# Audio tower on one core: a prologue with bias flips moved, unread TensorE products added and the first affine moved from GpSimd to VectorE

**Profile.** The page is one execution under the profiler, slowest core; times in us unless marked ns, Lnnn a source line. Parts: engine busy times, 40 slices in busy tenths (PEclk is TensorE's granted clock), DMA queues, the critical chain, the costliest instruction groups (busy, mean ns, idle before and its releaser), DMA issues. The chain is left out here.

```text
span 712.2 us, 14833 instructions
## 1 busy us (share of the span) xinstructions
PE 603.5 (85%) x5185; PEld 463.7 (65%) x5185; DVE 581.5 (82%) x964; ACT 443.1 (62%) x652; POOL 182.6 (26%) x229
## 2 busy tenths in 40 slices
PE   3589999999999999999999876999999900058997
PEld 2466888988888888988887652445433300028997
DVE  7527899999999999999999985887679996995442
ACT  1435576566765676565765544445799958948771
POOL 5311232223321332123322010000167723840000
PEclk9779999999999999999999977999999955579999
DMA  6432244414442244413443102000244154401442
GB/s 195 139 52 31 23 69 69 50 37 49 66 67 37 30 66 66 63 28 43 68 61 49 57 30 90 0 1 1 87 175 173 46 217 155 164 0 46 137 141 87
DMA packets 39719, 52.83 MB, mean 74 GB/s; under 512 B 6493, under 2 KB 32285, under 8 KB 39677
## 3 DMA queue, kind: packets, MB, share of 16 engines
q1 hardware_dynamic: 38524, 51.49, 32.3%
q10 hardware_dynamic: 1152, 0.79, 0.4%
HBM read 22.74 MB, written 16.81 MB: 56 GB/s over the span
## 5 line engine op out<-in xcount | busy, mean ns | idle before, releaser
L904 ACT ACTIVATE pt<-sbr 126x504 f32<-126x504 f32 x192 | 111.9, 617 | 35.9 <-PE ps L710 22.6
L816 DVE TENSOR_TENSOR sbr<-ps,biasT 126x504 f32<-126x504 f32 x192 | 119.9, 674 | 14.5 <-PE ps L691 14.4
L828 DVE TENSOR_REDUCE mx<-ps 126x2 f32<-126x504 f32 (+1 forms) x192 | 121.4, 674 | 12.3 <-PE ps L673 12.1
L670 PE MATMUL ps<-biasN,antib 126*126 126x504 bf16 x192 | 74.3, 387 | 2.8 <-DMA k_st<-kl 2.7
L978 POOL TENSOR_TENSOR ve<-mv,epsc 126x2 f32<-126x2 f32 x32 | 6.3, 195 | 263.9 <-DVE mv L849 263.9
L673 PE MATMUL ps<-k_st,q_st 65*126 65x252 f16 (+1 forms) x512 | 73.8, 245 | 0.0
L673 PEld LDWEIGHTS ps<-k_st,q_st 65*126 65x126 f16 x512 | 59.7, 137 | 17.3 <-issue 2.4
L1180 PE MATMUL ps<-x2t,wgT 128*128 128x504 f16 x288 | 64.5, 383 | 4.0 <-DVE x2t L1355 3.3
L1180 PE MATMUL ps<-x2t,wuT 128*128 128x504 f16 x288 | 63.4, 376 | 4.2 <-ACT raws L1582 4.2
L691 PE MATMUL ps<-q_st,k_st 66*126 66x252 f16 (+1 forms) x512 | 64.3, 248 | 1.7 <-DVE sbr L816 1.3
L1535 PE MATMUL ps<-wdT,raws 128*126 128x256 f16 x480 | 63.1, 273 | 1.0 <-DVE raws L1477 1.0
(11 more groups left out here) (208 smaller groups left out, 1445.2 us busy)
## 6 DMA issues: line engine op xcount, KB each, us to landing
up_raw<-raws SPq DMA_DIRECT2D x11, 756.0 KB, 3.2
x2t<-up_raw SPq DMA_DIRECT2D x6, 756.0 KB, 6.5
q_st<-qh SPq DMA_DIRECT2D x32, 128.0 KB, 3.9
k_st<-kh SPq DMA_DIRECT2D x32, 128.0 KB, 5.1
res<-hall SPq DMA_DIRECT2D x16, 252.0 KB
x2t<-res SPq DMA_DIRECT2D x16, 252.0 KB
out<-x2t SPq DMA_DIRECT2D x16, 252.0 KB
raws<-up_raw SPq DMA_DIRECT2D x5, 756.0 KB, 4.4
```

The costliest lines, as they stand in the source:

```text
L670: nc.tensor.matmul(dst, antib[0:TT], biasN[0:TT, heads[0]:heads[-1] + 1, N - w:N], start=True, stop=True)
L816: nc.vector.tensor_tensor(sbr[0:TT, n % 4].rearrange("p (h w) -> p h w", w=w), ps[0:TT, score_bank[name, n], 0:2 * N].rearrange("p (h w) - ...
L828: nc.vector.tensor_reduce(mx[0:TT, half, first:first + 2 * len(heads) - 1:2], ps[0:TT, score_bank[name, n], 0:2 * N].rearrange("p (h w) -> ...
L904: nc.scalar.activation(pt[0:TT, n // 3 % 2, n % 3], sbr[0:TT, n % 4], ACT.Exp).then_inc(S["exp_r"], 1)
```

**Old kernel.**

| what | value |
|---|---|
| runs | 713.15, 715.6, 717.41 us |
| profiled execution | 714.07 us, span 712.2 us |
| TensorE busy | 603.5 us, 85% |
| VectorE busy | 581.5 us, 82% |
| ScalarE busy | 443.1 us, 62% |
| VectorE addition 126x504 float32 (L816) | 674 ns each |
| low halves of the convolution's weights written | 12.79 us, for 1.80 us |
| first product of the first convolution (L616) | 17.92 us |
| start to start of its products | about 0.21 us until 22.8 us, about 0.11 us after it |

**Task.**

```python
# x: (16, 256, 128) -> h: (16, 252, 256)
win = x[:, idx, :].reshape(B, Tp, 5 * D)                      # 5 frames beside each other
h = relu(einsum('btk,ok->bto', win, W) + b)
h = gamma * (h - running_mean) * rsqrt(running_var + EPS) + beta
# attention, 16 heads of 16, on layernorm(h)
sim = einsum('bhid,bhjd->bhij', q, k) * scale + bias          # bias[h, i, j] = rel_emb[bucket(j - i), h]
sim = where(causal, -max, sim);  attn = softmax(sim)
h = h + (attn @ v) @ Wo + bo
# gated feed-forward, 256 -> 768 -> 256, on layernorm(h), with quantised weights and activations
h = h + ffn(layernorm(h))
```

**Patch.** Five things change, all in the prologue. The eight bias flips stood one behind each of P1[0] to P1[7] of step -1; four now stand behind batch 0's keys, two behind its values, and one each behind P1[0] and P1[1]. TensorE gets 40, 26 and 16 products of 256 columns, which nothing reads, in step -2. The transposes that spread the largest square weight over the partitions stand behind the first half of the first convolution and no longer ahead of it. The weights wk and wv are split behind the first relu, where wk stood ahead of it and wv behind it already. The multiplication and addition behind batch 0's relu go from GpSimd to VectorE.

```diff
-            lo_of(dve, len(banks) + 1)                       # end of dve_first
-            for j in range(2):                               # end of act_first
-                hi_of(act, len(banks) + j)
+            hi_of(act, len(banks))
-            spread(pe, 1, 5, 5, 0)                           # end of pe_first
...
-        FF_DVE = {(-2, ("stats", 2)): [("wlo", 0, 2)], (-1, P1[2]): [("wlo", 0, 3)],
+        FF_DVE = {(-2, ("stats", 2)): [("wlo", 0, 1), ("wlo", 0, 2)], (-1, P1[2]): [("wlo", 0, 3)],
...
-        FF_ACT = {(-2, ("relu", 2)): [("whi", 0, 2)], (-1, ("relu", 2)): [("whi", 0, 3)],
-                  (-1, ("va", 1)): [("flipT", 0, i) for i in range(4)],
-                  (-1, ("xh", 3)): [("flipT", 0, i) for i in range(4, 8)],
+        FF_ACT = {(-2, ("relu", 2)): [("whi", 0, 1), ("whi", 0, 2)], (-1, ("relu", 2)): [("whi", 0, 3)],
+                  (-1, ("kh", 1)): [("flipT", 0, i) for i in range(4)],
+                  (-1, ("va", 1)): [("flipT", 0, i) for i in (4, 5)],
+                  (-1, ("xh", 3)): [("flipT", 0, i) for i in (6, 7)],
...
-        for i in range(8):
-            FF_PE[-1, P1[i]] = [("flip", 0, i)]
+        FF_PE[-1, ("k", 1, 1)] = [("flip", 0, i) for i in range(4)]
+        FF_PE[-1, ("v", 1, 1)] = [("flip", 0, i) for i in (4, 5)]
+        for i in range(2):
+            FF_PE[-1, P1[i]] = [("flip", 0, 6 + i)]
+        FF_PE[-2, ("conv", 2, 2)] = [("wspread", 0, 0)]
+        FF_PE[-2, ("conv", 2, 5)] = [("unread", 0, 40)]
+        FF_PE[-2, ("xT", 3, 0)] = [("unread", 0, 26)]
+        FF_PE[-2, ("xnT", 2, 0)] = [("unread", 0, 16)]
...
+                elif name == "unread":
+                    for i in range(part):
+                        nc.tensor.matmul(ps[0:TT, 3, 0:256], wcT[:, 0, 0, 0:TT], wcT[:, 0, 0:2, 0:128], start=True,
+                                         stop=True)
+                elif name == "wspread":
+                    spread(pe, 1, 5, 5, 0)
...
                 elif name == "flip":
+                    pe.wait_ge(S["wall"], 2)
...
+                    if name == "stats" and isinstance(c, int) and c == 0:
+                        wait(dve, "relu_r", 1)
+                        wait(dve, "vec_ready", 5)
+                        affine(nc.vector, dve, 0)
...
+        def affine(vec, eng, c):
+            vec.tensor_tensor(h[0:TT], h[0:TT], bc[0:TT, 1:2, :].broadcast_to([TT, 2, C]), ALU.mult
+                              ).then_inc(S["v1_r"], 1)
+            wait(eng, "v1_r", c + 1)
+            vec.tensor_tensor(h[0:TT], h[0:TT], bc[0:TT, 2:3, :].broadcast_to([TT, 2, C]), ALU.add
+                              ).then_inc(S["h_r"], 1)
...
-                wait(pool, "relu_r", c + 1)                  # and the two gpsimd operations behind it
+                if not (isinstance(c, int) and c == 0):
+                    wait(pool, "relu_r", c + 1)
+                    affine(nc.gpsimd, pool, c)
```

More of the change, by code:

```diff
@@ L97, in audio_tower @@
         amax_x = sb("amax_x", [128, B])
-        names = """nhalf_set ff_in0 ff_in1 ff_in2 biasN_in cw_in w_loaded wspread ff_in ffT_ps ff_hi ff_lo consts wamax wall wpow winv_s wdq_s wdq_i wdq_w wT_ps wT_hi wT_lo wabs lines_ps lines_sb
+        names = """nhalf_set ff_in0 ff_in1 ff_in2 first_in cw_in w_loaded wspread ff_in ffT_ps ff_hi ff_lo consts wamax wall wpow winv_s wdq_s wdq_i wdq_w wT_ps wT_hi wT_lo wabs lines_ps lines_sb
             lines_dram bias_in flipT_ps biasT_r vec_ready rstd_ps cbx_r vec_in ident anti_in var_in pool_init dve_init
@@ L341, in sp_first @@
             sp.wait_ge(S["lines_dram"], 32)
-            sp.dma_start(biasN[0:TT], bass.AP(line_n, 0, [[1, TT], [LINE, H], [1, N]])).then_inc(S["biasN_in"], 16)
+            sp.dma_start(biasN[0:TT], bass.AP(line_n, 0, [[1, TT], [LINE, H], [1, N]])).then_inc(S["first_in"], 16)
             sp.dma_start(flipT[0:TT], bass.AP(line_t, 0, [[1, TT], [LINE, H], [1, N]])).then_inc(S["bias_in"], 16)
@@ L663, in pe_step @@
                             wait(pe, "dve_init", INIT)
-                            wait(pe, "biasN_in", 16)
+                            wait(pe, "first_in", 16)
                         wait(pe, "stack_in", 96 * (c + 1))
@@ L990, in pool_step @@
                 c = b + 2
-                wait(pool, "relu_r", c + 1)
[L992 to L996, removed]
+                if not (isinstance(c, int) and c == 0):
+                    wait(pool, "relu_r", c + 1)
+                    affine(nc.gpsimd, pool, c)
             if runs(b, 2):
```

**After the run.** Run time stayed within half a per cent, down by 0.33%.

The changed kernel takes 712.55 us (median of 13 runs, 709.86 to 715.36) against 715.32 us before (13 runs, 711.83 to 717.41). The ratio is 0.9967, 95% interval 0.9952 to 0.9982: 2.4 us faster (0.0033 of 715.32), between 1.3 and 3.4 us. Ratios and intervals in this text are taken over all runs of both kernels, so they need not be the ratio of the two medians, which lie 2.8 us apart here. A second set of 12 runs gave 713.42 us against 715.4 us, ratio 0.9966, interval 0.9951 to 0.9982.

A forecast was written before the change was run, and what follows sets the result against it. Until P2 at 63.06 us the kernel is a chain of single steps, so P2's start counts: P1 near 45.8 us, then some 11 us paced by VectorE, P2 near 58.5 us; 715.6 - 4.5 is 711.1 us, range 708.5 to 714.3 us.

The forecast's parts named there:

- P1 is paced by the flips before and by VectorE after: First score pass of batch 0: one flip per piece before; with two left, VectorE paces it, some 11 us against 16 us.
- The forecast time of P2, 58.5 us: First P2 piece of batch 0: starts near 58.5 us against 63.06 us before, 4.5 us gained.
- P1's start: First P1 piece: about 45.8 us against 47.13 us, bound by TensorE and no longer by the keys' DMA.
- the forecast 32.2 us: Batch 0's queries: start near 32.2 us against 33.99 us, with the unread products delaying the transposes by about 1 us.
- the path to the first relu gains 2 us at relu and 2.6 us at the normalised input `xn`: Prologue: relu near 22 us against 24.05 us; of 3.3 us gained at h, about 2.6 are kept.
- The affine: Multiplication and addition behind batch 0's relu: about 1.3 us on VectorE (two of 0.67 us) against 2.6 us on GpSimd.
- The wait that was forecast to set it: ScalarE ahead of batch 0's normalisation: it first copies batch 1's transposed input, which lands only at 26.4 us.
- the unread products hold the clock: TensorE, queries and keys: 24 products need 2.7 us at full clock, against about 5 us at 0.51.
- the lead at P2 reaches the end whole: From P2 to the end: no later work changes, so 4.5 us sooner at P2 is 4.5 us off the whole.
- every idle stretch of TensorE ahead of P2 as free: P1 to P2: VectorE's work alone was counted, some 11 us, with no clock fall in the sum.
- The strongest way to a slower kernel: TensorE: clock falls despite the products, transposes held until 32.6 us, flips take double, P1 near 53 us: 717 us.

**Why the prediction was right in its range and wrong in its sum.**

The forecast was 711.1 us, 4.5 us faster, range 708.5 to 714.3 us. Measured: 712.55 us, ratio 0.9967, 2.4 us faster. The way and the range were right, the size was nearly twice too large, and the account of which part earns it was wrong. P1 and P2 below are the first and the second score pass of batch 0, a flip is one of the eight TensorE products that make the transposed bias, and unread products are those that nothing reads.

**The main cause of the gain is the move of the flips out of the first score pass.** With the flips alone moved the kernel before became faster, ratio 0.9974 (0.9958 to 0.999); with them put back and all other parts kept, the gain was gone, 1.0007 (0.9978 to 1.0035), an interval that just touches the changed kernel's (0.9952 to 0.9982). Before, a flip stood behind each of the first eight P1 pieces, 1.89 us for the first and 1.01 to 1.06 us for the others, and P1 to P2 took 15.9 us. Moved behind the keys and values, six of them run ahead of P1, mostly in time in which TensorE would wait for the keys' DMA (3.29 us of waiting in the run with the flips put back), and P1 to P2 took 12.3 us and 10.7 us in the two traces of the changed kernel. The step that P1 is paced by the flips before and by VectorE after was right. How much of the gain comes this way no trace shows cleanly: in the one with the flips alone moved P2 starts only 0.4 us sooner, and that execution was the tenth fastest of its 12.

**The forecast time of P2, 58.5 us, was met at 58.56 us by luck.** Its own terms, P1 at 45.8 us and some 11 us of VectorE's work, give 56.8 us; 1.7 us more were in the sum without a source. The changed kernel's second trace, in which the clock stayed at 1.00, has P1 at 45.72 us and P2 at 56.41 us. In the first the clock fell, which the forecast did not have, and that took about as much as the 1.7 us. P1's start came right by luck too: the queries began 0.9 and 1.4 us after the forecast 32.2 us, and the flips, the convolution and the values ahead of P1 took less than was added for them (10.05 us from the last key product to P1, in place of 10.9 us).

**That the path to the first relu gains 2 us at relu and 2.6 us at the normalised input `xn` failed.** The first product of the convolution came at 15.59 us, 2.3 us sooner, but relu only at 23.78 us, against 24.05 us; in the second trace, where the convolution's weights landed 0.5 us sooner than in the first, relu came at 23.04 us. The forecast missed that the spread of the square weights now waits in TensorE's order behind half the convolution (19.49 and 19.21 us, against 17.01 us before), that the high halves of wq wait for it (22.14 and 21.41 us, against 19.89 us), and that relu stands behind them on ScalarE. The affine did shrink as forecast, to 0.67 and 0.69 us on VectorE. Still xn came at 30.18 and 28.92 us in the two traces, against 30.15 us. The wait that was forecast to set it, ScalarE's copy of the next batch's input, was not the last one: ScalarE then stood still 1.33 and 0.98 us for `nb`, which GpSimd writes. And of a lead at xn little is left at the queries, because VectorE writes `xl`, for which TensorE waits, behind the low halves of wv: 28.92 us at xn became 33.07 us at the queries, and 30.04 us with this whole path put back became 33.43 us. With the path put back the ratio was 0.994 (0.992 to 0.9961): it earns nothing that shows.

**That the unread products hold the clock was right; that this is worth time was not shown.** The granted clock was 1.00 from 35 to 40 us, not 0.51, and 24 products took 2.6 us, not 5. The Trainium skill, "TensorE: Matmul & The Clock Gate", Part 1, says that the default state is throttled and that activity releases it. The rows agree, with 0.50 to 0.57 from 30 to 40 us without the products and 1.00 with them. But without the products the kernel gave 0.996 and 0.9975, no less of a gain than with them. Its two traces start P2 at 62.00 and 61.76 us, 3.2 us or more behind the changed kernel's 58.56 us, and end sooner than its first. Which executions were profiled is part of this (without the products the seventh fastest of 10 and the tenth of 12, for the kernel before one 1.2 us under its median); whether it is all stays open.

**The step that failed in the sum is that the lead at P2 reaches the end whole.** P2 did start 4.5 us sooner in the first trace, and 6.65 us sooner in the second, but from there to the end the changed kernel took 654.8 and 651.6 us, against 649.1 us before. Of these 5.7 and 2.5 us, 5.0 and 1.3 us lie in the stretch from GpSimd's last write of `hall`, at the end of the attention part, to the first reduction of the gate values: 73.9 and 70.1 us against 68.9 us. The clock was 0.72, 0.57 and 0.50 in three windows of this stretch in the first trace. In six of the eight traces of other variants it took 68.5 to 68.8 us, and 69.9 us in two. With unread products in that stretch of both kernels they differ by 3.7 us and not 2.4 us, but the intervals overlap and the clock still fell in the kernel before, so how much a usual execution loses there stays open.

**The forecast also took every idle stretch of TensorE ahead of P2 as free.** With the flips gone P1 has a gap: TensorE has done seven pieces and stands still for 2.8 us, because the transpose of the maxima needs six reductions, and VectorE splits wo, takes batch 1's statistics and writes its `xl` between them. Behind it the clock fell to 0.50 in six of the seven traces with moved flips and the gap left as it is. Where it did not fall, P1 to P2 took 10.7 us; where it fell, 12.3 us in the same kernel and 13.2 us in the five others. With 24 unread products in the gap the clock stayed at 1.00, P1 to P2 took 10.7 us, P2 started at 56.28 us, and the kernel took 708.9 us against 713.88 us, ratio 0.9928 (0.9909 to 0.9947). That is 2.7 us more than the change gained (0.0038 of 714), and is the one filling of a gap whose worth the times show.

The strongest way to a slower kernel that the forecast named was a fall of the clock at the transposes and the early flips. It fell later, behind a gap that the change itself opened, and cost 1.6 us on the way from P1 to P2 in the changed kernel's first trace (12.3 against 10.7 us) instead of turning the result.

**What to carry to other kernels.**

Work moved out of a paced loop leaves a gap on the engine it left; look at how long that gap is and what the granted clock does behind it, before counting the move as pure gain. An early stage that starts sooner by some time need not end the kernel sooner by as much: read the lead again at each later landmark. Fill with unread products the gap that stands ahead of the critical stage, and test each filling by itself by its times: here 24 in the right gap gained 2.7 us, and 82 in others gained nothing that could be measured. When several parts come in one change, run it with each part undone, since the trace of one execution can be off by more than the whole gain.

**What the runs showed that was not expected.**

Two executions of the same changed kernel, the slowest of one set of runs and the fastest of another, differed by 5.4 us in span (713.4 and 708.0 us). Of this 2.15 us lay ahead of the first P2 piece and 3.8 us in the stretch before the feed-forward part (73.9 against 70.1 us), less 0.5 us the other way between them and at the end. The Trainium skill, "TensorE: Matmul & The Clock Gate", Part 1, says that the activity monitor is free-running and does not reset when a kernel starts. The traces fit this: the same instructions met the clock's falls at other places, once with 0.89 and once with 1.00 from 46 to 62 us. But the DMA of the weights also landed at another time in each (0.5 us apart), so they do not single it out.

Holding the clock is not always worth anything that shows: in the kernel before, unread products that made it 1.00 instead of 0.83, 0.68 and 0.84 in the windows 385 to 395, 405 to 415 and 415 to 425 us left the time at a ratio of 0.9997. The products may have cost what the clock gave back.
